# Longer prefix lead and reordered slots in the scan of a state-space layer

## The edit

The lead PL of the prefix goes from N + 5 to N + 7 units, and with it PZ = PL - 3, the lead of the four states on the PSUM way. The sums of turned products come at PL - 4 in place of PL - 3, which is four slots behind the product. ACT makes the prefix decay first in its slot, then the own decay. The sync queue turns the state h first, then the product. The softplus pieces of tile i + 2 (its projection, exp and ln), and the steps that hang on them (`prefix_u`, `turn_up`, `reverse_sum`), move two or more slots ahead; `evac_y` and `store_y` move one slot ahead.

```diff
--- before.py
+++ after.py
@@ -200,7 +200,7 @@
         rl += [slab[0][:, k * 2 * D : (k + 1) * 2 * D].bitcast(F32) for k in range(2)]
 
 
-        PL = N + 5
+        PL = N + 7
 
         PZ = PL - 3
 
@@ -232,6 +232,15 @@
         place = {it: k for k, it in enumerate(items)}
 
 
+        mm_at, exp_at, ln_at = {}, {}, {}
+        for i in range(2, NT):
+            for c in range(4):
+                mm_at[(i - 2) * N + 2 * c - 3] = (i, c)
+                exp_at[(i - 2) * N + 2 * c - 2] = (i, c)
+            for half in range(2):
+                ln_at[(i - 2) * N + 4 * half + 1] = (i, half)
+
+
         diag_order = [("P", z) for z in ZN]
         for k in range(N):
             diag_order += [("B", k)] if k in ZN else [("B", k), ("C", k)]
@@ -239,9 +248,9 @@
 
 
         y_at, c_at = {}, {}
-        for p in range(PL - 3, G):
+        for p in range(PL - 4, G):
             if not is_z(p):
-                c_at.setdefault(p - PL + 3 + (p % N == 0), []).append(p)
+                c_at.setdefault(p - PL + 4 + (p % N == 0), []).append(p)
         for k in range(G):
             y_at.setdefault(k - k % N + max(k % N + 3, 5 + (k % N) // 2), []).append(k)
 
@@ -358,17 +367,17 @@
             load_xo(1)
             for g in range(G):
                 i, n = divmod(g, N)
+                if not is_z(g):
+                    turn_h(g)
                 if g + PL < G and not is_z(g + PL):
                     turn_w(g + PL)
-                if not is_z(g):
-                    turn_h(g)
-                if n == 7 and i + 2 < NT:
+                if n == 5 and i + 2 < NT:
                     turn_up(i + 2)
-                if n == 6 and i >= 1:
+                if n == 5 and i >= 1:
                     store_y(i - 1)
                 if n == 8 and i + 1 < NT:
                     turn_u(i + 1)
-                if n == 6 and i + 3 < NT:
+                if n == 4 and i + 3 < NT:
                     load_xp(i + 3)
                 if n == 9 and i + 2 < NT:
                     load_xo(i + 2)
@@ -549,23 +558,24 @@
             fill(ahead[0])
             fill(ahead[1])
             ahead = ahead[2:]
-            for p in range(PL - 3):
+            for p in range(PL - 4):
                 if not is_z(p):
                     last_state(p)
                 elif ahead:
                     fill(ahead.pop(0))
             for it in ahead:
                 fill(it)
+            for g in (-3, -1):
+                dt_proj(*mm_at[g])
             for g in range(G + 3):
-                i, n = divmod(g, N)
                 for it in slot_items.get(g + 1, []):
                     fill(it)
                 for p in c_at.get(g, []):
                     last_state(p)
                 for k in y_at.get(g, []):
                     sum_states(k)
-                if i + 2 < NT and n in (0, 1, 4, 5):
-                    dt_proj(i + 2, (0, 1, 4, 5).index(n))
+                if g in mm_at:
+                    dt_proj(*mm_at[g])
 
 
             pe.wait_ge(a_y, NT)
@@ -746,21 +756,19 @@
             decay_own(0)
             decay_own(1)
             decay_own(2)
+            exp_dt(*exp_at[-2])
             for g in range(G):
                 i, n = divmod(g, N)
+                if g + PL < G:
+                    decay_prefix(g + PL)
                 if g + 3 < G:
                     decay_own(g + 3)
-                if g + PL < G:
-                    decay_prefix(g + PL)
-                if i >= 1 and n == 4:
+                if i >= 1 and n == 3:
                     evac_y(i - 1)
-                if i + 2 < NT:
-                    if n in (1, 2, 5, 6):
-                        exp_dt(i + 2, (1, 2, 5, 6).index(n))
-                    if n == 3:
-                        ln_dt(i + 2, 0)
-                    if n == 7:
-                        ln_dt(i + 2, 1)
+                if g in exp_at:
+                    exp_dt(*exp_at[g])
+                if g in ln_at:
+                    ln_dt(*ln_at[g])
             evac_y(NT - 1)
 
             def row_scale(tt):
@@ -1003,7 +1011,7 @@
                 if g + PZ < G and is_z(g + PZ):
                     last_state_z(g + PZ)
                 scan(g)
-                if n == 8 and i + 2 < NT:
+                if n == 6 and i + 2 < NT:
                     reverse_sum(i + 2)
                 if n == 10 and i + 1 < NT:
                     diag_D(i + 1)
@@ -1208,7 +1216,7 @@
                     times_C(g - 1)
                 if g + PL < G and not is_z(g + PL):
                     weigh(g + PL)
-                if n == 4 and i + 2 < NT:
+                if n == 2 and i + 2 < NT:
                     prefix_u(i + 2)
                 if n == 6 and i + 1 < NT:
                     own_u(i + 1)
```

## The program it belongs to

```python
dt = softplus(dt_in @ dt_proj_w.T + dt_proj_b)
dA = exp(dt[..., None] * A)                       # A = -exp(A_log), 16 states
dBx = dt[..., None] * B[:, :, None, :] * x[..., None]
h = dA_t * h + dBx_t                              # over 2048 steps
y_t = einsum('bdn,bn->bd', h, C_t)                # then + D * x
x = layernorm(x + y)
x = layernorm(x + int8_linear(x, W))              # 4096 x 4096
```

## The kernel as it stood

| | |
|---|---|
| median of 3 runs | 2655.79 us (2649.21 to 2681.45) |
| profiled execution | 2648.1 us, span 2646.5 us |
| cores, shortest to longest span | 2624.8 to 2646.5 us |
| PE busy | 1649.8 us (62%) |
| DVE (VectorE) busy | 1911.5 us (72%) |
| ACT busy | 1605.8 us (61%) |
| POOL (GpSimd) busy | 1383.8 us (52%) |
| DMA, mean | 179 GB/s; 917140 of 947205 packets under 512 B |
| scan (L981), 512 units | 1187.6 us on DVE, 2.3 us each |

### Profiler output for the unedited kernel

How to read it: one execution, slowest core, us unless ns; L and a number is a source line. 1 busy time by engine, 2 the same in 40 slices (tenths; PEclk the granted TensorE clock), 3 DMA queues, 4 the chain that set the end, 5 groups by cost and what they waited for, 6 DMA issues and landing times.

```text
span 2646.5 us, 47917 instructions; the slowest of 8 cores (2624.8 to 2646.5 us)
## 1 busy us (share of the span) xinstructions
PE 1649.8 (62%) x16304; PEld 1220.2 (46%) x16304; DVE 1911.5 (72%) x1438; ACT 1605.8 (61%) x1603; POOL 1383.8 (52%) x734
## 2 busy tenths in 40 slices
PE   4616555665566566655665566656224579999993
PEld 1115545554555455545554455556212335555541
DVE  1288887889788878887888788879565545555543
ACT  2357776777678767776777777766345534444420
POOL 0016887778778877887778777875122101111110
PEclk9956766666677667676666666667657789999996
DMA  9858898788988788788777888887777546555559
GB/s 323 268 129 132 152 145 161 150 151 153 163 159 149 152 163 155 150 152 161 147 153 156 158 161 146 158 154 132 224 275 275 181 149 196 209 208 192 199 201 335
DMA packets 947205, 474.95 MB, mean 179 GB/s; under 512 B 917140, under 2 KB 917268, under 8 KB 933272
## 3 DMA queue, kind: packets, MB, share of 16 engines
q1 hardware_dynamic: 930744, 343.96, 62.6%
q10 hardware_dynamic: 5472, 79.69, 8.6%
q0 software_dynamic: 10752, 48.24, 5.2%
HBM read 197.03 MB, written 56.63 MB: 96 GB/s over the span
## 4 chain that ended last, share of the span: by engine, by line
PE 25%; DMA 17%; issue 15%; ACT 13%; SPq 12%; DVE 10%; POOL 8%; ACTq 0%; DVEq 0%; POOLq 0%
PE ps_F L615 15%; POOL wr L1188 6%; DMA wT<-wr 5%; DVE hr L981 5%; SPq L340 4%; SPq L334 4%; DMA ye<-yT_st 4%; DMA xld<-xT 4%; ACT dAr L727 3%; PE ps_I L505 3%; ACT Er L718 3%; PE ps_T L598 2%; ACT Ez L718 2%; PE ps_y L539 2%; DMA hT<-hr 2%
## 5 line engine op out<-in xcount | busy, mean ns | idle before, releaser
L1188 POOL TENSOR_TENSOR wr<-Er,up 128x1024 bf16<-128x1024 bf16 x368 | 836.8, 2284 | 349.5 <-ACT Er L718 341.8
L981 DVE TENSOR_TENSOR_SCAN hr<-dAr,carry,ps_I 128x1024 bf16<-128x1024 bf16 x384 | 889.8, 2334 | 79.3 <-PE ps_I L505 78.0
L727 ACT ACTIVATE dAr<-dto,A_sb 128x1024 bf16<-128x1024 f32 x512 | 585.6, 1144 | 453.6 <-DVE hr L981 450.0
L505 PE MATMUL ps_I<-diagB,uT 128*128 128x128 bf16 x4096 | 439.4, 272 | 280.7 <-DVE hr L981 266.5
L505 PEld LDWEIGHTS ps_I<-diagB,uT 128*128 128x128 bf16 x4096 | 357.0, 125 | 338.4 <-issue 334.3
L615 PE MATMUL ps_F<-slab,xqT 128*128 128x512 bf16 x2048 | 458.6, 383 | 0.8 <-ACT slab L810 0.8
L718 ACT ACTIVATE Er<-dtp,A_sb 128x1024 bf16<-128x1024 f32 x384 | 435.5, 1135 | 14.6 <-DVE wr L937 8.5
L539 PE MATMUL ps_y<-hT,diagC 128*128 128x128 bf16 x3072 | 327.5, 275 | 148.6 <-DMA hT<-hr 147.6
L539 PEld LDWEIGHTS ps_y<-hT,diagC 128*128 128x128 bf16 x3072 | 263.5, 126 | 170.2 <-issue 168.1
L1199 POOL TENSOR_TENSOR gz<-hr,Crep 128x1024 bf16<-128x1024 bf16 x128 | 272.0, 2125 | 96.6 <-DVE hr L981 96.6
L615 PEld LDWEIGHTS ps_F<-slab,xqT 128*128 128x128 bf16 x2048 | 200.6, 99 | 235.1 <-issue 10.6
(11 more groups left out here) (94 smaller groups left out, 1840.6 us busy)
## 6 DMA issues: line engine op xcount, KB each, us to landing
Wn<-W ACTq DMA_DIRECT2D x30, 2048.0 KB, 9.4
xld<-xT SPq DMA_DIRECT2D x32, 1024.0 KB, 10.8
xp<-xT SPq DMA_DIRECT2D x32, 512.0 KB, 5.1
xo<-xT SPq DMA_DIRECT2D x32, 512.0 KB, 5.1
slab<-x_own SPq DMA_DIRECT2D x8, 2048.0 KB, 12.9
d_st<-slab POOLq DMA_DIRECT2D x8, 2048.0 KB, 13.9
dch<-d_st POOLq DMA_DIRECT2D x64, 256.0 KB, 4.5
r_st<-dch POOLq DMA_DIRECT2D x56, 256.0 KB, 4.8
```

The source lines that it names most:

```text
L505: mm = pe.matmul(ps[:, c * 128 : (c + 1) * 128], uT[i % 2][:, c * 128 : (c + 1) * 128], diagB[:, o : o + 128], start=True, stop=True)
L727: act.activation(dAr[g % 4][:], dto[i % 3][:], AF.Exp, scale=A_sb[:, g : g + 1]).then_inc(a_dA, 1)
L981: nc.vector.tensor_tensor_scan(hr[g % 5][:], dAr[g % 4][:], ps_I[place[("O", g)] % 2][:], first, OP.mult, OP.add).then_inc(v_O, 1)
L1188: g_.tensor_tensor(wr[k % 4][:], Er[k % 3][:], up[i % 2][:], OP.mult).then_inc(g_w, 1)
```

## On the chip

The edit saved 7.9% of the run time.

| | before | after |
|---|---|---|
| median, us | 2654.94 | 2450.59 |
| ratio, 95% interval | | 0.9214 (0.9148 to 0.928) |
| span of the slowest core, us | 2646.5 | 2452.2 |
| first and last scan start, us | 199.0, 1870.6 | 197.0, 1666.4 |
| one tile between them (32 tiles less one unit), us | 52.3 | 46.0 |

The account below looks back on a forecast made before the run. The prediction took VectorE to bind the scan stage. A gain of 3.2 us a tile over 31 tiles, 99 us, less 5 us before the first scan, gave 94 us, or 2562 us, range 2505 to 2632.

Parts of the forecast that it names:

- VectorE binds, 8 us of each tile idle: Scan stage: VectorE busy 424 of 500 us; of 52.9 us a tile, 44.8 us is work and 8 us idle.
- The carry copy's wait goes, 2.5 to 3.5 us a tile: VectorE, tile end: last product turned and summed earlier, so the copy's 4.16 us wait goes, saving 2.5 to 3.5 us.
- The new orders bring 0.5 to 1 us a tile: Sync queue and TensorE: part of 140 us waited for turned states returns as earlier scan inputs, 0.5 to 1 us a tile.
- the 7.5 us of waits a tile: VectorE waits over about 30 tiles: carry copy 108 us, scan inputs in PSUM 74, prefix inputs 44, together 226 us.
- Sum of 3.2 us a tile: Whole scan stage: net gain taken as 3.2 us a tile, over 31 tiles 99 us.
- One large product per slot on GpSimd: GpSimd: turned-state product moves to slots without a weighing, one large product per slot instead of none or two; no separate size.
- A tile can't go much under 48 us for the DMA engines: DMA engines: already busy 0.82 of the stretch, 43 us a tile, so about 48 us is the floor and transposes land later.
- Two more units ahead of the first scan cost 5 us: Before the first scan: two more units cost some 5 us, estimated as two scan-sized slots of 2.3 us.
- The way to a slower kernel, own decays late for the scans: Crowded DMA engines and late ACT decays stall scans, 8 us a tile, about 2800 us; chance of slower 0.06.

## Review

### Why the prediction was wrong

The kernel went from 2654.94 to 2450.59 us. I had forecast 2562 us with 2505 as the lower bound: right in direction, less than half of the size. The main cause: products of decay and prefix input came too late for everything behind them in order, in the sync queue and in TensorE's program. The change makes them early in two ways that overlap, the lead and ACT's order, and turns finished states ahead of them. The longer lead removes the wait of the carry copy on VectorE (92 us in 1300 us of the scan stage, none after). The orders remove most of the second loss, scan inputs formed late behind sums that waited for turned states and turned products: VectorE's waits for inputs in PSUM were 99 us in 1300 us before, 40 with the two orders alone, 21 with the whole change.

**VectorE binds, 8 us of each tile idle: right.** The stretch 1100 to 1600 us has it busy 424 us before and 490 us after, and a tile went from 52.3 to 46.0 us.

**The carry copy's wait goes, 2.5 to 3.5 us a tile: right, a little low.** 92 us over 1300 / 52.3 = 24.9 tiles are 3.7 us, and none is left. It is the lead, with its sums, that removes it: with the lead and its sums put back alone, the copy waited 68 us in 1300 us and the kernel took 2531 us; with both orders undone under the new lead it did not wait. There are three candidates for the reason, and none was tried alone: the two units, the fourth slot between product and sum, and a better place in the sync queue. In the kernel before, the last product of a tile was turned right behind a load of 512 KB and took 5.0 to 6.9 us to land, where the median is 2.8; the new lead puts it ahead of the load, where it landed in 2.7 to 4.7 us. The load alone is worth some 2 to 4 us a tile of that wait (an estimate from these landing times), so moving the load by two slots might have removed much of it. The forecast did not have this.

**The new orders bring 0.5 to 1 us a tile: this term failed.** I read the 140 us that TensorE waited for turned states as a small part of the loss, since TensorE was not the engine that binds. But its program is in order, and the scan's input stands behind the sum of a state and behind the sum of a product. VectorE's waits for inputs in PSUM were 99 / 24.9 = 4.0 us a tile before and 21 us over 28.3 tiles, 0.7 us, after. So this part gave 3.3 us a tile where 0.5 to 1 was credited, with no row to say that the rest would stay, though the same waits were counted in the 7.5 us of waits a tile. The shortfall of 2.3 to 2.8 us a tile is some 74 to 90 us over 32 tiles, of the 111 us between forecast and measurement. The two orders alone, with everything else as before, gave 2519 us in place of 2649.

**Sum of 3.2 us a tile: low by its own terms.** The two terms, 2.5 to 3.5 and 0.5 to 1, add up to 3 to 4.5 us; the forecast took 3.2, near the lower end, and gave no reason. The tile gained 6.3 us.

**How the parts share it.** State first in the queue alone gave 1.6 per cent (2607 us beside 2656), prefix decay first on ACT alone 3.1 (2573 beside 2658), both 4.9, the longer lead with the moved softplus slots alone 4.8, all together 7.9. ACT's order and the lead do the same thing: they make the product earlier. With the lead in place and the state first, undoing ACT's order cost nothing that can be told (2449 us); with the product first in the queue it was still worth 20 us (2521 us without it, 2501 with it). State first alone helped little because late products held TensorE too: its waits for states fell from 112 to 23 us in 1300 us, but it waited 150 us for products (137 before), and the scans still waited 70 us for their inputs. The queue's order does another thing, it keeps a finished state from waiting for a product. Undone under the new lead it cost 50 us (2501), and TensorE's wait for states was back, 172 us in 1300 us in place of 23. The moved softplus slots brought nothing measurable with the old lead (2531 us with them, 2519 without); with the new lead they were not undone.

**One large product per slot on GpSimd: not a cause.** I had noted that the new lead leaves GpSimd one large product in each slot, where it had none or two. With the four special states moved so that their products with C fall in slots that have a product of the prefix too, the kernel took 2435 us, no slower than the change.

**A tile can't go much under 48 us for the DMA engines: wrong.** I took the DMA share, 0.82 of the stretch, as 43 us of work a tile with little room. The tile came to 46.0 us at a share of 1.00. That transposes would take longer to land was right: a turned state landed 3.2 us after issue and a turned product 3.4 us (medians, 600 to 1400 us), where both took 2.8 us. But VectorE waited only 27 us in 1300 us, and VectorE at 98 per cent is what stops the tile.

**Two more units ahead of the first scan cost 5 us: not seen.** The first scan started at 199.0 us before and 197.0 us after. From the last scan's start to the end it was 775.9 us before and 785.8 us after; VectorE's waits there for the rows of y read back were 58.6 us before and 68.4 us after, which is of that size. Whether they are the cause was not tried.

**The way to a slower kernel, own decays late for the scans: did not happen.** No wait of a scan for an own decay is among the waits after. The three units of lead that ACT has there were enough.

### What to carry to other kernels

Add up the waits of the engine that binds, and ask of each what in the change could keep it; a wait that is credited at a quarter needs a row for the other three quarters. In a queue or a program in order, follow what stands behind the wait rather than the wait itself: a DMA queue that stood still for 6 us behind one product delayed a finished state, the sum of that state, and the scan's input behind the sum. Where an entry waits for a slow producer and another for the engine that binds, put the second first, or start the producer a slot or two earlier; do not add up the gains of both. And look at what a late entry rides behind: here it was a load of 512 KB.

### What the runs showed of the hardware

A transpose of 128 x 1024 bf16 held the sync queue for 1.22 us and landed 2.8 us after issue (median, 600 to 1400 us, before). Right behind a load of 512 KB it took 5.0 to 6.9 us, in 15 of 15 tiles.

GpSimd and VectorE slowed each other in one pair of instructions. The product of two bf16 tiles on GpSimd takes 2.12 us (median), also beside the scans, which read one operand from PSUM. Beside the `reverse_sum`, a scan over 1024 columns with both large operands in SBUF, it took 4.09 us, and `reverse_sum` itself ran from 2.32 to 4.35 us over its 32 times. Lines of the kernel before, of DVE and of POOL:

```profile
1127.24 3.09 DVE L915 TENSOR_TENSOR_SCAN dtp<-ones,tot,dtp 128x1024 f32<-128x1024 bf16 x1
```

```profile
1126.06 2.12 POOL L1199 TENSOR_TENSOR gz<-hr,Crep 128x1024 bf16<-128x1024 bf16 x1
1128.15 4.09 POOL L1188 TENSOR_TENSOR wr<-Er,up 128x1024 bf16<-128x1024 bf16 x1
1132.19 1.03 POOL L1179 CAST x<-xo 128x1024 bf16<-128x1024 f32 x1
```

The Trainium skill, page "GPSIMD Engine Reference", section "1. Specifications", says that GpSimd's SBUF interfaces are shared with VectorE, with contention beside VectorE instructions that have two SBUF inputs. These rows agree, with 4.09 us for 2.12. The two seem to take turns, which is an inference from these rows: `reverse_sum`, 2.32 us at its fastest, ends at 1130.33 us, about that long after the GpSimd product ahead of it (1128.18), and the next product ends at 1132.24, about 2 us after `reverse_sum`. After the change another GpSimd instruction is hit (the own input product, 4.33 us for 2.36), and the products of the prefix stay at 2.11 to 2.14 us. That this placement alone gains anything was not tried.

The granted clock of TensorE, a mean between its levels of 1.2 and 2.4 GHz (0.5 and 1.0), was 0.68 in the stretch 1100 to 1600 us before, with TensorE busy 306 of 500 us, and 0.73 after, with 330 us. The matmuls that make scan inputs took 272 ns each on average of the whole run before and 263 after. The clock does not simply follow the work: in the same stretch it was 0.73 at 309 us busy with both orders alone, and 0.70 at 326 us busy with the product turned first under the new lead.
